# A two-phase decoder on one core: another turn table and other places for the constant products in its second part

**Trace summary.** The page is one execution under the profiler, slowest core; times in us unless marked ns, Lnnn a source line. Parts: engine busy times, 40 slices in busy tenths (PEclk is TensorE's granted clock), DMA queues, the critical chain, the costliest instruction groups (busy, mean ns, idle before and its releaser), DMA issues.

```text
span 1537.8 us, 44388 instructions
## 1 busy us (share of the span) xinstructions
PE 1438.5 (94%) x19676; PEld 1264.5 (82%) x19676; DVE 1053.7 (69%) x2951; ACT 624.2 (41%) x1253; POOL 127.7 (8%) x267
## 2 busy tenths in 40 slices
PE   4999999999998689999989999999999999999996
PEld 3888888888884359989878989988998988998986
DVE  5758668577576948756777766577865667866666
ACT  4344353353355844532433533333542332552322
POOL 2111111111110000010000000000010010000000
PEclk8999999999999789999999999799998999999999
DMA  7000000000001110000000000000000000000000
GB/s 292 2 2 2 2 2 2 2 3 1 2 3 35 35 71 2 1 2 4 1 1 1 1 2 3 2 2 2 1 1 3 3 2 2 1 1 3 3 2 28
DMA packets 6526, 20.40 MB, mean 13 GB/s; under 512 B 2240, under 2 KB 4288, under 8 KB 5696
## 3 DMA queue, kind: packets, MB, share of 16 engines
q1 hardware_dynamic: 6336, 17.58, 3.2%
HBM read 16.53 MB, written 1.05 MB: 11 GB/s over the span
## 4 chain that ended last, share of the span: by engine, by line
PE 48%; DVE 10%; ACT 2%; issue 1%; POOL 1%; DVEq 0%; ACTq 0%
PE PS L2056 6%; PE PS L1917 6%; PE PS L1663 4%; PE PS L1629 4%; PE PS L1674 3%; PE PS L1642 3%; PE PS L1927 3%; PE PS L493 3%; DVE X L2434 2%; PE PS L1654 2%; PE PS L641 1%; PE PS L2366 1%; PE PS L2023 1%; DVE mx L591 1%; PE PS L502 1%
## 5 line engine op out<-in xcount | busy, mean ns | idle before, releaser
L493 PE MATMUL PS<-CC 128*128 128x128 f32 x1660 | 232.1, 283 | 0.0
L493 PEld LDWEIGHTS PS<-CC 128*128 128x128 f32 x1660 | 211.0, 197 | 4.9 <-issue 0.3
L482 POOL TENSOR_SCALAR SC<-mv 128x2 f32<-128x2 f32 x96 | 18.9, 197 | 1241.8 <-DVE mv L470 1241.4
L2056 PE MATMUL PS<-AR,PA 64*64 64x256 f32 (+43 forms) x2624 | 112.7, 301 | 0.8 <-issue 0.7
L1917 PEld LDWEIGHTS PS<-AR 64*64 64x64 f32 x3072 | 107.7, 140 | 6.6 <-issue 3.4
L1917 PE MATMUL PS<-AR 64*64 64x32 f32 (+1 forms) x3072 | 111.9, 223 | 1.0 <-issue 0.8
L641 PEld LDWEIGHTS PS<-vo,AR 128*64 128x64 f32 x2560 | 81.9, 138 | 16.5 <-issue 6.4
L474 DVE TENSOR_SCALAR xn<-X,mv,SC 128x128 f32<-128x128 f32 x192 | 57.7, 343 | 54.6 <-POOL SC L485 54.0
L2056 PEld LDWEIGHTS PS<-AR,PA 64*64 64x64 f32 x2624 | 88.7, 134 | 6.9 <-issue 3.2
L641 PE MATMUL PS<-vo,AR 128*64 128x18 f32 x2560 | 88.6, 212 | 4.7 <-DVE AR L1584 2.5
L591 DVE TENSOR_REDUCE mx<-PS 128x8 f32<-128x512 f32 x96 | 60.4, 681 | 18.7 <-PE PS L745 18.7
(11 more groups left out here) (419 smaller groups left out, 3102.0 us busy)
## 6 DMA issues: line engine op xcount, KB each, us to landing
WC<-in_cw SPq DMA_DIRECT2D x1, 5438.5 KB, 19.1
PA<-in_fd SPq DMA_DIRECT2D x1, 2624.0 KB, 9.8
PA<-in_stat SPq DMA_DIRECT2D x2, 1280.0 KB, 5.9
CC<-in_const SPq DMA_DIRECT2D x1, 1065.0 KB, 8.1
out<-X SPq DMA_DIRECT2D x1, 1024.0 KB, 5.1
PA<-in_aw SPq DMA_DIRECT2D x1, 975.0 KB, 11.5
AR<-in_raw SPq DMA_DIRECT2D x1, 832.0 KB, 8.1
AR<-in_intw SPq DMA_DIRECT2D x1, 576.0 KB, 9.1
```

Source lines behind the costliest of these rows:

```text
L493: T.matmul(bank[int(b)][:, 0:P], lhsT=ident, rhs=CC[:, 0:P], start=True, stop=True)
L2056: m = T.matmul(out_[:, :, first:SEQ], lhsT=FD[rows, tap:tap + 64], rhs=d.vp[rows, :, first + 1 - shift:SEQ + 1 - shift], start=starts, sto ...
```

**Timings so far.**

| | before |
|---|---|
| median of 3 runs | 1532.43 us (1527.53 to 1540.35) |
| the profiled execution: its own time | 1539.65 us |
| its span | 1537.8 us |
| mean granted TensorE clock | 0.964 |
| TensorE busy, matmuls | 1438.5 us (94%), x19676 |
| VectorE busy | 1053.7 us (69%) |
| ScalarE busy | 624.2 us (41%) |
| GpSimd busy | 127.7 us (8%) |

**Computes.**

```python
x = x + _L0_attn_ref(_layernorm(x, axis=-1), ...)
x = x + _L0_xattn_ref(_layernorm(x, axis=-1), ctx_1024, ctx_1024, ...)
x = x + _L0_ffn_ref(_layernorm(x, axis=-1), ...)
...                      # L1: attn, xattn, ffn
x = x + _L2_attn_ref(...)      # causal linear attention
x = x + _L2_xattn_ref(...)     # latents, 16 heads of 64
x = x + _L2_ffn_ref(...)       # router, top 2 of 8, rank-16 products
x = x + _L3_attn_ref(...)      # delta rule, short convolutions, three FIR filters
x = x + _L3_xattn_ref(...)     # rotary cross attention
x = x + _L3_ffn_ref(...)       # top 2 of 8 experts and a shared one
return x
```

**Patch.** Only tables change; the generators and what they compute stay. Counted from the tables:

| | before | after |
|---|---|---|
| constant products in part A | 469 | 471 |
| constant products in part C | 361 | 259 |
| of those, by twenty equal stretches of part C's other TensorE steps | 21 0 4 32 28 18 0 0 20 55 16 2 1 23 56 15 0 5 29 36 | 14 0 3 26 18 12 0 0 17 39 8 0 0 21 41 6 0 3 25 26 |
| TensorE steps in part C of the two streams; of the two asides | 736; 312 | 736; 312 |

Part C's tables for TensorE, ScalarE and VectorE also order the four chains otherwise, most of all in the places where asides (last digit 2 and 3) come in. GpSimd's table is the same. In part A two products are added and one is moved.

```diff
         FILL_A = ("033333333333333333333333333333333333333333333300000000022111115511111000000000000115555111111111"
-            "155110111110000000001111111111111111111133333333333333333333322222222222200000000444441500000000"
+            "155110111110000000001111111111111111111133333333333333333333322222222222200000004444415000000000"
...
         TURNS_A = {
             "tensor": (21, 12, 20, 11, 10, 242, 21, 62, 20, 152, 11, 22, 21, 10, 11, 30, 11, 22, 11, 52, 11, 10, 22,
...
-                10, 11, 30, 22, 21, 12, 11, 22, 10, 21, 10, 21, 10, 21, 22, 21, 32, 20, 12, 10, 31, 12, 40, 11,
+                10, 11, 30, 22, 21, 12, 11, 12, 10, 21, 10, 21, 10, 21, 22, 21, 32, 20, 12, 10, 31, 12, 40, 11,
...
-        FILL_C = ("022222221100000000000211133333000000000003300000000000000111100000003311115514111111122222220011"
-            "222222044440000000000000000000000000000000001111000033111111111111111110000000001124444444555666"
-            "664403333300000000000000330000000000000000000011110000331111111111111111100000000011244444455566"
-            "6660000000000000000000000300000000000111111110000311111111111111500000422")
+        FILL_C = ("022110000000000000000000000003300000000000010000331551111101122222220022244400000000000003000000"
+            "000000000100331111111111111000011244456663322222200000000003300000000000000000110000111111111111"
+            "1000011244466000222000000000000000000000011111110111111111150000333")
         TURNS_C = {
-            "tensor": (21, 14, 20, 21, 20, 54, 11, 24, 10, 51, 50, 21, 24, 21, 20, 24, 20, 74, 31, 24, 21, 30, 11, 10,
-                11, 30, 21, 13, 20, 13, 11, 12, 11, 23, 12, 13, 11, 23, 11, 13, 10, 11, 23, 11, 13, 10, 21, 23,
...
+            "tensor": (21, 14, 20, 21, 20, 11, 24, 10, 51, 50, 21, 24, 21, 20, 24, 20, 74, 51, 30, 11, 20, 11, 20, 11,
+                13, 11, 13, 10, 21, 10, 23, 12, 11, 10, 23, 12, 23, 11, 23, 11, 13, 11, 10, 12, 11, 10, 23, 11,
...
-            "scalar": (10, 21, 10, 31, 30, 11, 10, 31, 30, 21, 20, 13, 21, 13, 20, 12, 13, 21, 12, 23, 21, 23, 10, 21,
...
+            "scalar": (10, 21, 10, 31, 30, 11, 10, 31, 30, 21, 10, 13, 10, 21, 13, 10, 21, 10, 13, 12, 13, 11, 13, 10,
...
```

More of the change, by code:

```diff
@@ L1110, in decoder @@
         FILL_A = ("033333333333333333333333333333333333333333333300000000022111115511111000000000000115555111111111"
-            "155110111110000000001111111111111111111133333333333333333333322222222222200000000444441500000000"
-            "000001155551111111111551101111100000000011111111111111111111333333333333333333333222222222222000"
-            "000004444415000000000000011555511111111115511011111000000000111111111111111111113333333333333333"
-            "3333322222222222200000000444441500000000000001155551111111111551101111000000000000000")
+            "155110111110000000001111111111111111111133333333333333333333322222222222200000004444415000000000"
+            "000011555511111111115511011111000000000111111111111111111113333333333333333333332222222222220000"
+            "000014444415000000000000011555511111111115511011111000000000111111111111111111113333333333333333"
+            "333332222222222220000000014444415000000000000011555511111111115511011111000000000000000")
         TURNS_A = {
@@ L2560, in pool_part_c @@
                 yield from pool_l3_ffn(st)
-        FILL_C = ("022222221100000000000211133333000000000003300000000000000111100000003311115514111111122222220011"
-            "222222044440000000000000000000000000000000001111000033111111111111111110000000001124444444555666"
-            "664403333300000000000000330000000000000000000011110000331111111111111111100000000011244444455566"
-            "6660000000000000000000000300000000000111111110000311111111111111500000422")
+        FILL_C = ("022110000000000000000000000003300000000000010000331551111101122222220022244400000000000003000000"
+            "000000000100331111111111111000011244456663322222200000000003300000000000000000110000111111111111"
+            "1000011244466000222000000000000000000000011111110111111111150000333")
         TURNS_C = {
-            "tensor": (21, 14, 20, 21, 20, 54, 11, 24, 10, 51, 50, 21, 24, 21, 20, 24, 20, 74, 31, 24, 21, 30, 11, 10,
[33 rows of a table removed]
-            "scalar": (10, 21, 10, 31, 30, 11, 10, 31, 30, 21, 20, 13, 21, 13, 20, 12, 13, 21, 12, 23, 21, 23, 10, 21,
[15 rows of a table removed]
-            "vector": (21, 20, 11, 10, 11, 10, 21, 10, 11, 20, 51, 40, 21, 10, 21, 40, 81, 70, 11, 20, 31, 13, 20, 13,
[33 rows of a table removed]
+            "tensor": (21, 14, 20, 21, 20, 11, 24, 10, 51, 50, 21, 24, 21, 20, 24, 20, 74, 51, 30, 11, 20, 11, 20, 11,
[32 rows of a table added]
+            "scalar": (10, 21, 10, 31, 30, 11, 10, 31, 30, 21, 10, 13, 10, 21, 13, 10, 21, 10, 13, 12, 13, 11, 13, 10,
[16 rows of a table added]
+            "vector": (20, 21, 10, 21, 10, 21, 10, 11, 20, 51, 40, 21, 10, 21, 40, 81, 70, 11, 20, 31, 10, 23, 10, 13,
[32 rows of a table added]
             "pool": (31, 30, 51, 50, 111, 110, 61, 60, 31, 30, 51, 50, 51, 50, 111, 110, 61, 60, 81, 30, 51, 100,
```

**Outcome.** About level: a run takes 0.34% less time than it did.

| | before | after |
|---|---|---|
| median, 22 runs each | 1535.67 us (1527.53 to 1546.56) | 1529.91 us (1523.49 to 1542.01) |
| ratio to before, 95% interval | | 0.9966 (0.9951 to 0.9981) |
| two repeats on other occasions, ratios | | 1.0007 (0.9985 to 1.0028); 0.9976 (0.9951 to 1.0001) |
| profiled execution: time, span, mean clock | 1539.65, 1537.8, 0.964 | 1525.39, 1524.1, 0.974 |

The forecast was 1520 us, 12 us less, from a median of 3 runs of the kernel before; its 22 runs have a median 3.3 us higher. The measured gain is 5.8 us between the medians, and smaller in both repeats. The pair of profiles, 13.7 us apart in span, exaggerates it: over the 22 runs of the kernel after, time and mean granted clock lie on a line of -1182 us per 1.00 of clock (correlation -0.94).

The account below looks back on a forecast made before the run. TensorE was taken to bound part C. From 1532.4 us, 11 us for removed constant products and 2 for the new order came off, 0.6 for part A was added: about 1520 us, between 1500 and 1542.

Parts of the forecast that it names:

- a share of the chain taken for a price: Part C: constant products hold about 40 us of the chain through L493; removing 102/361 of them saves 11 us, ceiling 30.
- The new order of real work: Part C: reordering may save a little of the remaining waits, such as 11.8 us ahead of the norms' transposes; 2 us allowed.
- The two products added in part A: Part A: two more constant products cost 0.6 us at most.
- the half-clock stretches: 20 us windows at granted clocks of 0.73 to 0.85, losing 3.0 to 5.4 us each; counted unchanged in the likeliest case.
- The fear of a falling clock: Clock falls once more per four iterations, about 5 us each, half of 11 us returns: about 1547 us; over 1% slower: 0.15.

**Why the prediction was wrong: right sign, the freed time mis-sized.**

The measured 1529.9 us lie inside the range of 1500 to 1542 us; what failed is the size of the gain, 5.8 us or less where 12 were forecast. Two terms are used below. The time counted at full clock is time x mean granted clock, the clock loss is the rest; where two kernels' clocks differ by 0.02 or more, the first is too low by an estimated 8 us and more, for within the runs of one kernel it falls by 3.9 us for each 0.010 of clock.

**The main cause.** 102 of 361 constant products (matmuls of two constant blocks that no other instruction reads) left part C, the kernel's second part, and with them 30 us of TensorE's busy time, and the kernel became 5.8 us faster between the medians (ratio 0.9966, 0.9951 to 0.9981), with 1.0007 and 0.9976 in two repeats. The removal itself gave next to nothing, because most of the products had been standing where TensorE would wait anyway. With the thinning alone, in the old order, TensorE was 29.8 us less busy with constant products, its summed waits grew by 21.5 us, and the kernel took 1.0001 (0.9984 to 1.0018) and 0.9999 (0.9976 to 1.0023) of the time before. In the two repeats the whole change has a smaller clock loss, by 2.9 and 3.5 us, and pays for it with 3.1 and 1.2 us more time at full clock. The 5.8 us of the first set can't be divided so, for the clocks of the kernel before on that occasion are not on record.

**The step that failed: a share of the chain taken for a price.** The prediction gave the constant products 40 us on the chain of waits (the work that ended last, as the profile follows it back from the end) and took 102/361 of it as the saving, 11 us. The thinning alone measured 0.9 and 2.5 us less at full clock, and -0.5 and +0.6 us in mean time, where the prediction had 11 us less. In the profiles 24.5 us of the products did leave the chain, from 40 to 15.5 us, more than the average sample, and the time did not follow. The chain names the releaser that came last, and others stood close behind it. With exactly those 142 products left out that the chain named, for 40 us, the time counted at full clock fell by 14.8 us only, about 7 after the correction above; TensorE's summed waits grew from 29.5 to 56.5 us, and the kernel became 17.6 us longer, for its clock fell from 0.968 to 0.948. Leaving out the other 219, which had no share of the chain, made it 25.5 us longer, with 11.1 us less at full clock, of which some 2 stand after the correction. Leaving out all 361 took 29.4 of 106 us off the time at full clock, about 11 corrected. In the other direction the share did hold: 102 products more cost 11.9 us, since little waiting was left to fill.

**The new order of real work.** The prediction counted it as 2 us saved. Against the old order, both with 259 products at the same places, it took 0.7 us more in one set and 2.8 us less in another, so neither a gain nor a loss is shown. With the 361 products put back into it, the kernel took 1.0027 (1.0011 to 1.0042) and 1.0009 (0.998 to 1.0038): 6.1 and 8.2 us more at full clock, 2.8 and 6.6 us less clock loss than the kernel before. Without any constant product the two orders were equal (1578.6 and 1579.0 us). Part of the 6 to 8 us may be that the products put back stand next to others instead of where the new order has waits; that was not separated. The two products added in part A, 0.6 us in the prediction, are not to be seen: without them the kernel after took 0.9997, with them 1.0007, on one chip.

**The clock.** The prediction left the half-clock stretches unchanged in its likeliest case and feared 20 us more from thinner filling. For 102 products fewer the first was near enough: the clock loss moved by +0.4 and +3.1 us in the old order. The fear of a falling clock was justified in direction, for larger cuts: evenly thinned to 180 products the kernel took 1.0043 (1.0013 to 1.0073), with none 1.0303 (1.0266 to 1.0339) at a mean clock of 0.921 against 0.968. In the other direction 102 products more cost 1.008 (1.006 to 1.01) and bought no clock. So the kernel before stood at the upper end of the flat part of this curve, and a quarter fewer, spread either way, did not move it far. The curve holds for even spreading: with 219 products kept and whole groups left out the kernel took 1.0116 (1.0072 to 1.016), more than with 180 evenly, though on another chip.

| constant products in part C (old order) | ratio | change at full clock, us | change of clock loss, us |
|---|---|---|---|
| 463 | 1.008 | +7.9 | +4.0 |
| 361 | 1 | 0 | 0 |
| 259, at the places of the kernel after | 1.0001, 0.9999 | -0.9, -2.5 | +0.4, +3.1 |
| 259, evenly | 1.001, 1.0013 | -3.3, -3.5 | +5.7, +6.7 |
| 180, evenly | 1.0043 | -7.1 | +14.5 |
| 0 | 1.0303 | -29.4 | +75.7 |

**How far the profiles mislead.** The profile before is one execution at a mean clock of 0.964, the one after at 0.974. One kernel's own runs scatter along -1182 us per 1.00 of clock, so a pair of single profiles shows 13.7 us where the medians show 5.8. A reader of two traces alone would have credited the change with over twice its worth.

**What stays open.** Whether the change has a gain of its own at all: the ratios 0.9966, 1.0007 and 0.9976 lie between 0.3% faster and no change, and one interval of three lies wholly below 1. Two of the intervals, 0.9951 to 0.9981 and 0.9985 to 1.0028, do not even overlap, so chips or occasions differ by more than one set's interval tells. Why the new order keeps a higher mean clock (0.970 against 0.968, and 0.968 against 0.965, in the repeats) was not isolated; without constant products both orders had 0.921.

**What to carry to other kernels.**

A filler's share of the chain of waits is no forecast of what removing it gives: look for the releaser right behind it, and expect most of the freed time to come back as waits (here 21.5 of 29.8 us). The two directions are priced apart: here 102 products fewer moved the mean time by between -0.5 and +3.2 us, and 102 more cost 11.9 us. Where fillers hold a clock, measure the curve from none to more than there are before tuning places; on its flat part the orders tried here moved terms of 1 to 8 us against each other. And compare many runs with their clocks, since one execution's clock can outweigh such a change.

**What the runs showed of the hardware.**

The clock did not fall only at idle time. In the kernel before it fell between 801 and 803 us, inside a wait of TensorE of 3.92 us that ended at 802.97 us, and stayed low until about 808 us; and it fell at about 969 us, where TensorE had no idle time at all:

```profile
801.00:802.00 1.00, 0.00 (x0) 0.00 (x0) 0.93 (x4) 0.00 (x0) 0.00 (x0) 0.91 0.00 0
802.00:803.00 1.00, 0.03 (x1) 0.04 (x1) 1.00 (x5) 0.00 (x0) 0.00 (x0) 0.50 0.00 0
800.00:804.00 4.00, 1.03 (x5) 1.03 (x6) 3.90 (x11) 0.71 (x3) 0.70 (x1) 0.73 0.00 0
804.00:808.00 4.00, 4.00 (x26) 3.05 (x25) 1.09 (x3) 1.06 (x4) 0.00 (x0) 0.50 0.00 0
964.00:968.00 4.00, 4.00 (x131) 3.57 (x129) 0.96 (x2) 2.37 (x5) 0.00 (x0) 1.00 0.01 4
968.00:972.00 4.00, 4.00 (x48) 3.87 (x48) 1.87 (x9) 1.65 (x3) 0.00 (x0) 0.63 0.00 0
972.00:976.00 4.00, 4.00 (x43) 3.82 (x43) 2.84 (x4) 1.98 (x4) 0.00 (x0) 0.50 0.02 4
```

0.50 is the lower of the two levels, 1.2 of 2.4 GHz. What TensorE did ahead of the second fall, from the timeline, were products with small tiles and few columns:

```profile
966.94 0.62 PE L2013 MATMUL PS<-WC,AR 128*128 128x20 f32 x4
967.49 0.39 PE L2015 MATMUL PS<-WC,CC 1*128 1x20 f32 x2
967.81 0.62 PE L2013 MATMUL PS<-WC,AR 128*128 128x20 f32 x4
968.69 1.63 PE L1917 MATMUL PS<-AR 64*64 64x32 f32 x32
```

The Trainium skill, page "TensorE: Matmul & The Clock Gate", section "Why this matters for your kernels", advises to avoid idle gaps between bursts of matmuls so that the clock doesn't drop. The fall inside the wait of 3.92 us agrees with that; the second fall, with TensorE busy 4.00 of every 4.00 us, is not of that kind. Here, then, a busy share alone did not say whether the clock would hold; what in the products ahead of the fall brought it on was not tested.
